# Preparing the small weights inside the first norm pass, and four dummy products per tile in the last one

## The edit

The buffers of the raw small weights live for the whole kernel instead of the load block. The load block no longer waits for them: the wait and the derived weights move to the DVE program of n1, as five parts run after tiles 6, 9, 12, 15 and 18 and a sixth at its end, and the head products to the end of n1's PE program. The `const` table has a semaphore of its own, waited for in the load block. In n5 four dummy products stand before each tile's scores instead of two. The diff is cut to its core; the remaining buffers and semaphores move like those shown.

```diff
+        raw_vt = sbuf(stack, "raw_vt", [D, H0, D])
...
+        spare = sbuf(stack, "spare", [128, SPANS["pick1"][0] - keep_w])
...
+        SMALL_COUNT = 55
+        SMALL = 16 * (SMALL_COUNT + 1)
+        small_in, prep, vo_done = plain("small_in"), plain("prep"), plain("vo_done")
...
-                    act.dma_start(const[:, :], ap["const"][:, 0:keep_w]).then_inc(small_in, 16)
+                    act.dma_start(const[:, :], ap["const"][:, 0:keep_w]).then_inc(const_in, 16)
...
                     act.wait_ge(bias_in, 32)
+                    act.wait_ge(const_in, 16)
...
-                    pe.wait_ge(small_in, SMALL)
-                    for h in range(H0):
-                        rows = slice(D * (h % 2), D * (h % 2) + D)
-                        mm = nc.tensor.matmul(bank[7][rows, D * (h // 2):D * (h // 2) + D], raw_vt[:, h, :],
-                                              raw_o[:, h, :], start=True, stop=True)
-                    mm.then_inc(vo_done, 1)
-
-                @block.vector
-                def _(dve):
-                    count = [0]
-
-                    def step(ins):
-
-                        ins.then_inc(prep, 1)
-                        count[0] += 1
-                        return count[0]
-
-                    dve.wait_ge(small_in, SMALL)
...
-                    dve.wait_ge(vo_done, 1)
-                    step(nc.vector.tensor_copy(w_vo[:, :, :].rearrange("p g m -> p (g m)"), bank[7][:, 0:D * H0 // 2]))
-                    dve.wait_ge(prep, count[0])
+        prepared = [0]
+
+        def prepare(dve, part):
+
+            def step(ins):
+                ins.then_inc(prep, 1)
+                prepared[0] += 1
+                return prepared[0]
+
+            if part == 0:
+                dve.wait_ge(small_in, SMALL)
+                step(nc.vector.tensor_copy(pick0[:, :, :].rearrange("p e m -> p (e m)"), spare_table("pick0")))
+                step(nc.vector.tensor_copy(banned[:, :], spare_table("banned")))
+                step(nc.vector.tensor_copy(b_e3[:, 0, :], raw_b3[:, 0, :]))
+                step(nc.vector.tensor_scalar(unmix[:, :], mix[:, :], -1.0, 1.0, ALU.mult, ALU.add))
+            if part == 1:
+                step(nc.vector.tensor_tensor(decay[:, 0:T], raw_decay[:, 0:T], table("causal")[:, 0:T], ALU.mult))
+                step(nc.vector.tensor_tensor(decay[:, T:T + REM], raw_decay[:, T:T + REM], table("causal")[:, T2:T2 + REM], ALU.mult))
+                dve.wait_ge(prep, 4)
+                step(nc.vector.tensor_tensor(raw_b3[:, 1, :], raw_b3[:, 0, :], b_e3[:, 0, :], ALU.subtract))
+                for n in range(3):
+                    step(nc.vector.tensor_scalar(w_kvr[:, 0, n, :], raw_kvr[:, n, :], mix[:, n:n + 1], None, ALU.mult))
+            if part == 2:
+                dve.wait_ge(prep, 10)
+                step(nc.vector.tensor_copy(b_e3[:, 1, :], raw_b3[:, 1, :]))
+                for n in range(3):
+                    step(nc.vector.tensor_scalar(w_kvr[:, 1, n, :], raw_kvr[:, n, :], unmix[:, n:n + 1], None, ALU.mult))
+            if part == 3:
+                dve.wait_ge(prep, 14)
+                step(nc.vector.tensor_tensor(b_e3[:, 2, :], raw_b3[:, 1, :], b_e3[:, 1, :], ALU.subtract))
+                step(nc.vector.tensor_tensor(raw_q2[:, 0, :], raw_q[:, 0, :], spare_table("sign_q"), ALU.mult))
+                step(nc.vector.tensor_copy(raw_q2[:, 1, :], raw_q[:, 1, :]))
+                step(nc.vector.tensor_tensor(raw_q2[:, 2, :], raw_q[:, 2, :], spare_table("sign_k2"), ALU.mult))
+            if part == 4:
+                dve.wait_ge(prep, 18)
+                step(nc.vector.tensor_scalar(w_q[:, :, :], raw_q2[:, :, :], ln1[:, :], None, ALU.mult))
+                for h in range(2):
+                    rows = slice(D * h, D * h + D)
+                    step(nc.vector.tensor_scalar(w_rt[rows, E1 * h:E1 * h + E1], raw_rt[rows, :], ln2[rows, :], None, ALU.mult))
+                    step(nc.vector.tensor_scalar(w_v[rows, h, :], raw_v[rows, :], ln1[rows, :], None, ALU.mult))
+            if part == 5:
+                dve.wait_ge(vo_done, 1)
+                step(nc.vector.tensor_copy(w_vo[:, :, :].rearrange("p g m -> p (g m)"), bank[7][:, 0:D * H0 // 2]))
+                dve.wait_ge(prep, prepared[0])
...
-                                keep_busy(0, 2)
+                                keep_busy(0, 4)
...
+                        if setup:
+                            pe.wait_ge(small_in, SMALL)
+                            for h in range(H0):
+                                rows = slice(D * (h % 2), D * (h % 2) + D)
+                                mm = nc.tensor.matmul(bank[7][rows, D * (h // 2):D * (h // 2) + D], raw_vt[:, h, :],
+                                                      raw_o[:, h, :], start=True, stop=True)
+                            mm.then_inc(vo_done, 1)
+                            pe.wait_ge(prep, 1)
                         if router == 0:
-                            keep_busy(7, 10)
+                            keep_busy(6, 10)
...
+                            if setup and t % 3 == 0 and 3 < t < 19:
+                                prepare(dve, t // 3 - 2)
...
+                        if setup:
+                            prepare(dve, 5)
...
-                norm_pass("n1", resid, keep=normed)
+                norm_pass("n1", resid, keep=normed, setup=True)
```

More of the change, by code:

```diff
@@ L225, in build, with spare_table @@
         ln_eps, rms_eps, att_eps, both_eps = (eps[:, n:n + 1] for n in range(4))
+        raw_vt = sbuf(stack, "raw_vt", [D, H0, D])
+        raw_o = sbuf(stack, "raw_o", [D, H0, D])
+        raw_kvr = sbuf(stack, "raw_kvr", [128, 3, D])
+        mix = sbuf(stack, "mix", [128, 3])
+        unmix = sbuf(stack, "unmix", [128, 3])
+        raw_decay = sbuf(stack, "raw_decay", [128, T + REM])
+        raw_q = sbuf(stack, "raw_q", [128, 3, 128])
+        raw_q2 = sbuf(stack, "raw_q2", [128, 3, 128])
+        raw_v = sbuf(stack, "raw_v", [128, 32])
+        raw_rt = sbuf(stack, "raw_rt", [128, E1])
+        raw_b3 = sbuf(stack, "raw_b3", [128, 2, D])
+        spare = sbuf(stack, "spare", [128, SPANS["pick1"][0] - keep_w])
+        def spare_table(name):
+            a, b = SPANS[name]
+            return spare[:, a - keep_w:b - keep_w]
+        SMALL_COUNT = 55
+        SMALL = 16 * (SMALL_COUNT + 1)
+        small_in, prep, vo_done = plain("small_in"), plain("prep"), plain("vo_done")
         late = sbuf(stack, "late", [128, max(NT * 8 * E1, 3 * WIDE)])
@@ L234, in build @@
             b_tok = sbuf(ctx, "b_tok", [128, 1])
[L235 to L250, removed]
             image_in = [plain(f"image_in{g}") for g in range(GROUPS)]
@@ L254, in build @@
             tok_w_in = plain("tok_w_in")
-            small_in = plain("small_in")
             zeroed = plain("zeroed")
@@ L258, in build @@
             gelu_done = plain("gelu_done")
-            vo_done = plain("vo_done")
-            prep = plain("prep")
             small = []
@@ L297, in build @@
             load_small()
-            SMALL = 16 * (len(small) + 2)
+            assert len(small) == SMALL_COUNT
             first_half, second_half = small[:len(small) // 2], small[len(small) // 2:]
-            bias_in = plain("bias_in")
+            bias_in, const_in = plain("bias_in"), plain("const_in")
             with nc.Block() as block:
@@ L424, in keep_busy, with norm_pass @@
                                  start=True, stop=True)
-        def norm_pass(tag, src, layer_norm=True, twice=None, keep=None, router=0, logits=None, choice=None, weights=None):
+        def norm_pass(tag, src, layer_norm=True, twice=None, keep=None, router=0, logits=None, choice=None, weights=None, setup=False):
             W = WIDE
```

## The computation

```python
h = gelu(einsum('bnk,kd->bnd', unfold(x), weight) + bias)      # image tokens
h = concatenate([h, txt], axis=1)
h = h + linear_attention(layernorm(h))       # out = sum over heads of node_h @ Wo_h
h = h + experts_relu_top2(layernorm(h))      # 6 experts
h = h + time_mixing(layernorm(h))            # xk = x*mix + shifted*(1-mix); k = xk @ Wk ...
y = layernorm(h)
y = y + softmax_attention(rmsnorm(y, ln1))
y = y + experts_silu_top2(rmsnorm(y, ln2))   # 8 experts, router = softmax(flat @ router_w.T)
return h + y
```

## Baseline

| what | value |
|---|---|
| time, median of 3 runs | 2344.71 us (2340.47 to 2356.43) |
| profiled execution: own time, span | 2339.7 us, 2337.9 us |
| PE busy | 2149.6 us, 92% |
| DVE busy | 1732.7 us, 74% |
| ACT busy | 1265.0 us, 54% |
| mean granted clock of TensorE | 0.978 |
| granted clock by slice of 58.4 us | 9 tenths or more in all slices but the 29th, 1636.5 to 1695.0 us, which reads 6 tenths |

### Its profile

One profiled execution on the slowest core, in us unless ns is written; L12 is line 12 of the kernel. 1 busy time (PEld: TensorE's weight loads), 2 busy tenths in 40 slices (PEclk: granted clock), 3 DMA queues, 4 the chain that ended last, 5 costly groups with the idle time before them and its releaser, 6 DMA issues. The chain is left out here.

```text
span 2337.9 us, 53219 instructions
## 1 busy us (share of the span) xinstructions
PE 2149.6 (92%) x21608; PEld 1107.1 (47%) x21608; DVE 1732.7 (74%) x2329; ACT 1265.0 (54%) x2409; POOL 288.7 (12%) x455
## 2 busy tenths in 40 slices
PE   5899999999999999888878999998999999999999
PEld 3356666666664333256525666665533333333332
DVE  0377777777774788569888888885688888777777
ACT  1655555555556566563376888887533333333332
POOL 0011111111110122111141111110000000000000
PEclk9999999999999999999999999999699999999999
DMA  8000000000000000000000000001000000000000
GB/s 277 1 2 2 2 2 2 2 2 2 2 2 1 1 1 2 1 2 3 2 1 2 2 2 2 2 2 44 1 5 9 5 9 9 9 5 9 9 5 13
DMA packets 10281, 26.81 MB, mean 11 GB/s; under 512 B 4920, under 2 KB 7992, under 8 KB 9016
## 3 DMA queue, kind: packets, MB, share of 16 engines
q1 hardware_dynamic: 7764, 21.62, 2.9%
q10 hardware_dynamic: 2276, 1.79, 0.3%
HBM read 18.62 MB, written 4.78 MB: 10 GB/s over the span
## 5 line engine op out<-in xcount | busy, mean ns | idle before, releaser
L1464 ACT ACTIVATE e_silu<-banks 128x984 f32<-128x984 f32 (+3 forms) x209 | 206.8, 990 | 428.1 <-PE banks L1402 426.1
L1504 DVE TENSOR_TENSOR e_prod<-banks,e_silu 128x984 f32<-128x984 f32 (+3 forms) x209 | 246.7, 1180 | 118.9 <-ACT e_silu L1464 110.7
L991 DVE TENSOR_TENSOR a_sc<-banks,const 128x1168 f32<-128x1168 f32 x128 | 175.4, 1371 | 149.4 <-PE banks L819 149.4
L1508 DVE TENSOR_TENSOR e_hg<-banks,e_prod 128x984 f32<-128x984 f32 (+3 forms) x209 | 246.9, 1181 | 8.3 <-PE banks L1417 1.1
L1402 PE MATMUL banks<-normed,e_w 64*128 64x492 f32 (+2 forms) x836 | 229.7, 626 | 2.6 <-PEq L180 2.6
L1427 PE MATMUL banks<-e_hg,e_w 128*64 128x492 f32 (+2 forms) x836 | 218.3, 601 | 0.7 <-DVE e_hg L1508 0.7
L1407 PE MATMUL banks<-normed,e_w 64*128 64x492 f32 (+2 forms) x836 | 209.0, 577 | 0.2 <-DVE e_prod L1504 0.2
L1899 ACT ACTIVATE s_pr<-s_pr,s_mx 128x128 f32<-128x128 f32 x512 | 156.6, 393 | 17.7 <-DVE s_mx L1960 17.7
L832 PE MATMUL banks<-a_sc,a_xt 128*64 128x292 f32 x1024 | 154.1, 421 | 0.8 <-ACT a_gs L932 0.8
L976 POOL TENSOR_TENSOR a_qn<-a_q,a_di 128x584 f32<-128x584 f32 x64 | 91.4, 1429 | 491.9 <-ACT a_di L926 491.9
L915 ACT ACTIVATE a_relu<-banks 128x584 f32<-128x584 f32 x128 | 84.1, 657 | 104.5 <-PE banks L788 101.4
(11 more groups left out here) (255 smaller groups left out, 4145.2 us busy)
## 6 DMA issues: line engine op xcount, KB each, us to landing
image<-in_x SPq DMA_DIRECT2D x4, 2048.0 KB, 19.6
out_h<-resid SPq DMA_DIRECT2D x18, 246.0 KB, 2.1
resid<-in_txt SPq DMA_DIRECT2D x1, 4096.0 KB, 42.6
e_w<-in_w SPq DMA_DIRECT2D x4, 340.0 KB, 5.6
w_tok<-in_wtok SPq DMA_DIRECT2D x2, 400.0 KB, 5.1
n_raw_pick<-in_const SPq DMA_DIRECT2D x1, 704.0 KB, 8.0
const<-in_const ACTq DMA_DIRECT2D x1, 701.0 KB
spare<-in_const ACTq DMA_DIRECT2D x1, 521.0 KB
```

Source lines behind the costliest of these rows:

```text
L991: nc.vector.tensor_tensor(sc[:, ring, :, :], psum[:, SCB:SCB + 4, 0:W], table("causal")[:, 0:W].unsqueeze(1).broadcast_to([128, 4, W]), AL ...
L1464: nc.scalar.activation(silu[0:n, :, 0:w], psum[0:n, AB:AB + 2, 0:w], ACT.Silu).then_inc(s["silu"].sem, 1)
L1504: nc.vector.tensor_tensor(prod[0:n, :, 0:w], psum[0:n, BB:BB + 2, 0:w], silu[0:n, :, 0:w], ALU.mult).then_inc(s["product"].sem, 1)
L1508: nc.vector.tensor_tensor(hg[0:n, at % RING, :, 0:w], psum[0:n, SPB:SPB + 2, 0:w], prod[0:n, :, 0:w], ALU.mult).then_inc(s["gated"].sem, 1)
```

## Expected

It took a chain of last small transfer and DVE's derived weights to bound the start, and PE at half clock n5. Minus 5.8 us and minus 11.5 us made minus 17.3 us, near 2328 us, range 2316 to 2346 us.

## Measured

The kernel needs nearly the same time, 0.29% less.

Over 20 executions of each, the changed kernel has a median of 2331.88 us (2326.39 to 2335.95) and the kernel before 2337.41 us (2331.83 to 2356.43), 5.5 us less. The ratio is 0.9971, with a 95% interval of 0.9957 to 0.9985. The three runs shown above had a median of 2344.71 us; the 20 show that this was a high draw.

The account below looks back on a forecast made before the run.

Parts of the forecast that it names:

- The term for n5: n5 and the experts' start: four dummies likely hold the clock, saving 8 and about 5 us, less 1.5 us: minus 11.5 us.
- The term for the start: Load block to n1: n1 starts 6.5 us earlier without the wait, less 0.7 us for preparation in n1: minus 5.8 us.
- The way to the other side: n5: clock falls anyway, two more dummies cost 7.4 us over some 10 tiles, giving 2346 us; holding got 6 in 10.

## Afterwards

### Why the prediction was right in direction and three times too large

The time forecast, 2328 us, was 4 us from the measured 2331.88 us. The gain forecast, 17.3 us, was not: measured are 5.5 us between medians. That the time came so close is luck. The two errors partly cancel, since the kernel before was itself 7.3 us faster over 20 executions (2337.41 us) than over the first three (2344.71 us).

**Main cause.** In the typical execution nearly all of the gain comes from the preparation leaving the load block: with it alone the kernel took 2331.38 us, 5.1 us less than the 2336.48 us of the kernel before that ran beside it; the whole change took 2331.88 us against 2337.41 us. The four dummy products alone gave 2335.25 us, 1.2 us less than before. They remove a fall of TensorE's clock that, judged by the mean clocks, most executions of the kernel before don't have.

**The term for n5, minus 11.5 us, was the step that failed.** It expected a held clock to save 8 us in n5's tiles and 5 us at the start of the experts, less 1.5 us for two more dummies per tile. It took the 41 us at half clock of one profiled execution for the kernel's normal course. A second trace of the unchanged kernel, at 2335.09 us, had the clock at 1.00 from 1640 to 1670 us and took 53.10 us for n5 instead of 60.52, and with the change it took 53.68 and 55.01 us. Of 35 executions of the kernel before, 9 took 2344 us or more at mean clocks of 0.970 to 0.977; with four dummies none of the 20 of the change, 12 of the dummies alone and 10 with the preparation brought forward took over 2338.54 us. With two dummies and the preparation moved, one of 12 took 2349.93 us. None of those 9 was traced, so the link from these times to n5 goes by the mean clocks: 0.978 in the traced execution with the fall, 0.979 or more in the other 26. So the mechanism stands and its frequency was missed: the dummies lower the mean (2339.72 to 2335.45 us when they alone are added), and the median by 1.2 us.

Two traces of one unedited program differ at the same place in mid-kernel, with 41 us of low clock in one (span 2337.9 us) and some 10 us in the other (2333.3 us). The Trainium skill, "TensorE: Matmul & The Clock Gate", section "What's actually happening", calls the gate's activity window free-running: it doesn't restart with the kernel, so the number of products that one kernel runs at the low clock at its start varies from run to run. The traces here agree in that the low clock varies between executions of one program; what decides about the fall in n5 they don't show.

**The size within a falling execution was nearly right in n5, partly by offsetting slips, and too large behind it.** For n5 a saving of 8 us less 1.5 us for the dummies was forecast, 6.5 us, and 6.84 us lie between the first trace of before and that of the change. The 8 us were eight tiles at 1.0 us, with 3.4 us for a tile at half clock read from a count of records. The timeline has six tiles of 3.94 us there and two of 2.11 us that are only scored; the held clock saved 60.52 - 53.10 = 7.42 us. With the clock held n5 took 53.10 and 53.68 us with two dummies per tile and 53.68 to 55.01 us in four traces with four, so the two more cost about 1.0 us on average. For the experts' start 5 us were forecast and 1.77 us came. PE idles at the border between the blocks, and in the changed kernel too the clock fell there (0.81 and 0.84 in the windows from 1670 and 1680 us), so that the first expert product took place at half clock in both. In the 20 us behind its start the granted clock was 0.77 before and 0.89 after, which is 9.2 and 4.4 us at half clock: the change took away some 5 us of low clock there, not 10.

**The term for the start, minus 5.8 us, was right in its mechanism, with the cost inside n1 put too low.** Ahead of n1 6.5 us were forecast: in three traces with the old load block n1 starts at 66.04, 66.25 and 66.14 us, in four with the new one and the same n1 at 60.13, 61.33, 61.14 and 59.38 us, 5.65 us less on average. For the preparation in n1 0.7 us were charged. n1 took 38.25, 39.28 and 39.73 us with the old arrangement and 40.98, 40.32, 40.00 and 40.68 us with the new, 1.4 us more. The cause of part of it is shown: two groups of preparation stand behind DVE's last multiplication, and with them and the head products brought forward the wait at the end of n1 fell from 4.63 to 2.94 us, and n1 took 39.74 us. The rest of the cost stays open. What is left at linear attention is 4.2 us, close to the differences in the medians (5.1 us from the preparation alone, 3.4 us from adding it to the four dummies).

**The way to the other side didn't happen.** It was that the clock falls with four dummies too. None of the four traces with four dummies shows a long fall in n5. Its price per tile was sized rightly: two dummies were put at 0.74 us at half clock, and 3.94 - 3.30 = 0.64 us were measured.

**Lost in the trace of the change, but not by the change:** the 4.25 us between linear attention and n5. That stretch took 1519.69, 1522.25 and 1522.63 us in three traces of the old program, and 1523.94, 1522.13, 1523.54, 1518.32 and 1518.15 us in five of the new, on average 0.3 us less with the new. Where the clock happens to fall goes along with it, above all at the start of the first experts: the two short ones are those at full clock there.

**Open:** what decides whether the clock falls in n5. And four of the 35 executions of before took 2356 to 2360 us at mean clocks of 0.970 to 0.972, more than the fall in n5 explains (8.6 us between the first two traces). No trace caught one.

### What to carry to other kernels

Before a clock fall in a trace is priced, see whether the kernel's other executions have it: a spread of times far above the fastest, with mean clocks that fall along with them, suggests that it comes and goes, a second trace can show it, and then its removal is worth its price times its frequency. Dummy products are cheap where other engines set the pace at full clock (about 1.0 us over n5 for two more per tile), dearer where the clock falls all the same (0.64 us per tile for two), and best judged by the slowest executions and the mean, not the median. Work taken out of a serial border is worth its whole length only if none of it ends up behind the last step of the pass that takes it in.

### What was not expected of the hardware

One unedited program had 41 us at half clock in and behind n5 in one trace and some 10 us in another, and the falls elsewhere moved as well. At the start of the first experts 10 us had a clock of 0.56 to 0.62 in four traces, and the stretch from there to softmax attention took 442.7 to 442.9 us; with 1.00 in two others it took 438.7 and 439.0 us. Other falls in that stretch differ too, so not all of the 4 us belongs to this one.

Low clock cost much less than its share of full-speed work. By the granted clocks of its windows, the first trace of before has 41.0 us at half clock from 1652.8 us on and another 6.8 us at n5's start; that of the change has 10.4 us in all from 1620 to 1690 us. These 37.4 us more cost 8.6 us, 0.23 us for each. Between the two traces of the unchanged kernel, with the same dummies in both, 34.2 us more (47.8 against 13.6 us from n5's start to 1700 us) cost 9.1 us from n5 on, 0.27 us for each. In n5 other engines set the pace at full clock, so PE's slack absorbs a part.

The Trainium skill, the same page, section "Terms", puts the penalty at the throttled time times (1 - K/N), K/N being the share of clock pulses let through, which for half rate is one half of it. As an estimate from that page the 37.4 us would have cost 18.7 us; measured are 8.6 us, and the measurement decides.
